# Semaphores, order and banks of the two narrow attentions in a four-block decoder kernel

**Trace summary.** The page is one execution under the profiler, slowest core; times in us unless marked ns, Lnnn a source line. Parts: engine busy times, 40 slices in busy tenths (PEclk is TensorE's granted clock), DMA queues, the critical chain, the costliest instruction groups (busy, mean ns, idle before and its releaser), DMA issues. The chain is left out here.

```text
span 908.3 us, 14657 instructions
## 1 busy us (share of the span) xinstructions
PE 755.4 (83%) x4650; PEld 628.6 (69%) x4650; DVE 579.6 (64%) x1490; ACT 419.6 (46%) x1279; POOL 400.3 (44%) x374
## 2 busy tenths in 40 slices
PE   5888479999899999996569999676647999996765
PEld 3566369999689998874457887354446888884754
DVE  6555566444599998884646776577745466666545
ACT  3655034445355555552135775486503456653211
POOL 6542221221276644432123775777432278874000
PEclk9555679999999999998879999656677999998668
DMA  6000001111000000000014442000010222200000
GB/s 250 2 1 1 24 12 48 35 35 47 1 1 1 2 6 1 1 1 0 7 30 136 137 142 95 0 2 1 1 34 25 83 93 71 77 29 0 1 0 24
DMA packets 14279, 33.13 MB, mean 36 GB/s; under 512 B 1744, under 2 KB 5864, under 8 KB 13952
## 3 DMA queue, kind: packets, MB, share of 16 engines
q1 hardware_dynamic: 14208, 32.26, 10.6%
HBM read 31.63 MB, written 0.62 MB: 36 GB/s over the span
## 5 line engine op out<-in xcount | busy, mean ns | idle before, releaser
L1227 PE MATMUL banks<-input_hi,weights_in_lo 128*128 128x512 f32 x296 | 126.1, 426 | 27.3 <-PEq L1505 14.1
L1227 PE MATMUL banks<-input_lo,weights_in_hi 128*128 128x512 f32 x296 | 121.3, 410 | 0.0
L1227 PE MATMUL banks<-input_hi,weights_in_hi 128*128 128x512 f32 x296 | 120.4, 407 | 0.0
L998 ACT ACTIVATE probabilities<-banks,neg_max 128x128 f32<-128x128 f32 x256 | 89.8, 376 | 55.4 <-ACTq L995 55.4
L1227 PEld LDWEIGHTS banks<-weights_out,hidden 128*128 128x128 f32 x864 | 100.5, 192 | 3.1 <-DVE hidden L2277 1.0
L1227 PE MATMUL banks<-weights_out,hidden 128*128 128x128 f32 x864 | 101.3, 275 | 0.7 <-ACT att_feat L1146 0.7
L1093 ACT ACTIVATE hidden<-banks,cols 128x512 f32<-128x512 f32 x80 | 54.6, 688 | 79.3 <-ACTq L1091 79.2
L696 POOL TENSOR_TENSOR rstd<-var_eps,neg_half 128x4 f32<-128x4 f32 x24 | 25.0, 1043 | 143.7 <-POOLq L695 132.4
L1227 PEld LDWEIGHTS banks<-input_hi,weights_in_lo 128*128 128x128 f32 x296 | 59.1, 200 | 41.9 <-issue 29.8
L821 POOL TENSOR_TENSOR hidden<-hidden,scratch 128x512 f32<-128x512 f32 x48 | 61.9, 1291 | 19.5 <-ACT hidden L1112 17.1
L1295 PE MATMUL banks<-identity,probabilities 128*128 128x128 f32 x256 | 58.1, 399 | 14.6 <-PEq L1293 14.5
(11 more groups left out here) (269 smaller groups left out, 1842.7 us busy)
## 6 DMA issues: line engine op xcount, KB each, us to landing
scratch<-cw_rows SPq DMA_DIRECT2D x19, 512.0 KB, 3.9
weights_out<-w_in SPq DMA_DIRECT2D x17, 256.0 KB, 3.0
weights_in<-w_in SPq DMA_DIRECT2D x8, 512.0 KB, 3.4
weights_in<-w_in SPq DMA_DIRECT2D x9, 256.0 KB, 3.1
weights_in<-w_in SPq DMA_DIRECT2D x16, 128.0 KB, 2.2
weights_out<-w_in SPq DMA_DIRECT2D x16, 128.0 KB, 2.2
wq<-w1q_in SPq DMA_DIRECT2D x1, 1024.0 KB, 4.7
wo<-w1o_in SPq DMA_DIRECT2D x1, 1024.0 KB, 6.8
```

The costliest lines, as they stand in the source:

```text
L998: act.activation(prob[:, n // 2 % 2, h, :], b8(n % 3)[:, i, :], ACT.Exp, bias=neg_max8[:, n % 4, i:i + 1], accum_out=z[:, n // 2 % 2, h:h ...
L1227: return pe.matmul(o, l, rh, start=start, stop=stop, **kw)
```

**Starting point.**

| | before |
|---|---|
| median of 3 runs | 912.75 us |
| profiled execution, its own time | 910.07 us |
| its span in the trace | 908.3 us |
| mean granted TensorE clock (1 is 2.4 GHz) | 0.855 |
| TensorE busy | 755.4 us (83%) |
| VectorE busy | 579.6 us (64%) |
| ScalarE busy | 419.6 us (46%) |
| GpSimd busy | 400.3 us (44%) |
| exponentials of the plain attention begin | 17.6 us |
| last exponentials of the pruned attention begin | 652.1 us |

**Computes.**

```python
def _L0_xattn_ref(q, k, v, ...):                     # the plain one
    wq = (q @ wq_w.T + wq_b).reshape(b, t, H, DH)    # likewise wk, wv
    scores = jnp.einsum('bthd,bshd->bhts', wq, wk) / jnp.sqrt(jnp.float32(DH))
    probs = jax.nn.softmax(scores, axis=-1)
    attn = jnp.einsum('bhts,bshd->bthd', probs, wv)
    return attn.reshape(b, t, d) @ wo_w.T + wo_b

def _pruned_attention(q, k, v):                      # in _L2_xattn_ref
    scores = jax.nn.softmax(jnp.einsum('bhqd,bhkd->bhqk', q, k) / math.sqrt(D_K), axis=-1)
    keep = int(S * PRUNE_KEEP)
    col_sum = jnp.sum(scores, axis=2)
    _, idx = jax.lax.top_k(col_sum, keep)
    mask = jnp.zeros((B, H, S), scores.dtype).at[..., idx].set(1.0)
    return jnp.einsum('bhqk,bhkd->bhqd', scores * mask[:, :, None, :], v)

x = x + _L0_xattn_ref(_layernorm(x), ctx_1024, ctx_1024, ...)
...
x = x + _L2_xattn_ref(_layernorm(x), ctx_1024, ctx_1024, ...)
```

**Change tried.** Semaphores of the two attentions are doubled, one for the plain and one for the pruned, and count upward: a stage waits for a count that it works out from its unit, nothing is lowered, and most signals come from the instruction itself and no longer from a separate one behind a wait. In the plain attention TensorE runs `values` ahead of `turn` within a step, and VectorE runs `scale_out` with lag 3 behind the maxima. In the pruned one, groups 2 and 3 turn and rank in bank 2 and put their outputs into bank 3, both free of scores by then; VectorE's order changes for the ranks of group 2, the copies of the last two outputs and the second copies; and the padding of the ranks moves off to the end of the rank before. The output projection uses banks 4 and 5 in place of 2 and 3. The diff is cut to its core; of the semaphore declarations a part is shown.

```diff
-        qk_ready = sem("qk_ready")
-        qk_free = sem("qk_free")
-        scores_done = sem("scores_done")
-        neg_max_ready = sem("neg_max_ready")
+        qk_ready = [sem("qk_ready_plain"), sem("qk_ready_pruned")]
+        scores_done = [sem("scores_done_plain"), sem("scores_done_pruned")]
...
                 def exps(it, n):
-                    act.wait_ge(neg_max_ready, 1)
-                    act.sem_inc(neg_max_ready, -1)
+                    act.wait_ge(neg_max_ready[prune], n + 1)
                     for i in range(8):
                         h = 8 * (n % 2) + i
                         act.activation(prob[:, n // 2 % 2, h, :], b8(n % 3)[:, i, :], ACT.Exp,
                                        bias=neg_max8[:, n % 4, i:i + 1],
-                                       accum_out=z[:, n // 2 % 2, h:h + 1]).then_inc(st.sem, st.one())
-                    act.wait_ge(st.sem, st.n)
-                    act.sem_inc(scores_free, 1)
-                    act.sem_inc(exps_done, 1)
-                    if not prune:
-                        act.sem_inc(probs_ready, 1)
+                                       accum_out=z[:, n // 2 % 2, h:h + 1]).then_inc(exps_done[prune], 1)
...
+                def second_free(n):
                     if n == 0:
                         pe.wait_ge(queries_ready, 2 * prune + 2)
-                    for part, done in ((0, probsT_done), (1, probsT_done_b)):
-                        pe.wait_ge(turn_free[part], 1)
-                        pe.sem_inc(turn_free[part], -1)
+                    elif not prune and n % 2 == 0:
+                        pe.wait_ge(out_copied[prune], n // 2)
+                    elif prune and 6 <= n < 14 and n % 4 == 2:
+                        pe.wait_ge(ranked_read, n // 4)
+                    elif prune and 6 <= n < 14 and n % 4 == 3:
+                        pe.wait_ge(v_kept_ready, n // 4)
+                    elif prune and n >= 8 and n % 4 == 0:
+                        pe.wait_ge(out_copied[prune], n // 4 - 1)
+                    else:
+                        pe.wait_ge(second_copied[prune], n)
+
+                def turn(it, n):
+                    if prune:
+                        pe.wait_ge(probs_ready, n + 1)
+                    else:
+                        pe.wait_ge(exps_done[prune], 8 * (n + 1))
+                    if n == 0:
+                        pe.wait_ge(queries_ready, 2 * prune + 2)
+                    else:
+                        pe.wait_ge(first_copied[prune], n)
+                    for part, done in ((0, first_turned), (1, second_turned)):
+                        if part == 1:
+                            second_free(n)
                         for i in range(4):
                             t = pe.transpose(b4(6 + part)[:, i, :],
                                              prob[:, n // 2 % 2, 8 * (n % 2) + 4 * part + i, :], ident[:, :])
-                        t.then_inc(done, 1)
...
                 def values(it, n):
-                    pe.wait_ge(probsT_ready, 2)
-                    pe.sem_inc(probsT_ready, -2)
-                    pe.wait_ge(v_ready, 1)
-                    pe.sem_inc(v_ready, -1)
-                    pe.wait_ge(inverse_wide_ready, 2)
-                    pe.sem_inc(inverse_wide_ready, -2)
-                    pe.wait_ge(turn_free[1], 1)
-                    pe.sem_inc(turn_free[1], -1)
+                    pe.wait_ge(inverse_wide_ready, n + 1)
+                    pe.wait_ge(v_ready[prune], n // 2 + 1)
+                    pe.wait_ge(second_copied[prune], n + 1)
...
+                def rank_bank(g):
+                    return bank[7] if g < 2 else bank[2]
+
+                def out_bank(g):
+                    return bank[7] if g < 2 else bank[3]
 
                 def turn_sums(it, n):
-                    pe.wait_ge(colsum_ready, 1)
-                    pe.sem_inc(colsum_ready, -1)
-                    pe.wait_ge(turn_free[1], 1)
-                    pe.sem_inc(turn_free[1], -1)
-                    pe.transpose(bank[7][0:2 * H, 0:P], col_sum[:, n // 4 % 2, :, :].rearrange("p b h -> p (b h)"),
+                    pe.wait_ge(colsum_ready, n + 1)
+                    if n // 4 < 2:
+                        pe.wait_ge(second_copied[prune], n + 3)
+                    elif n // 4 == 2:
+                        pe.wait_ge(exps_done[prune], 8 * 14)
+                    pe.transpose(rank_bank(n // 4)[0:2 * H, 0:P],
...
                 def values_kept(it, n):
-                    pe.wait_ge(v_kept_ready, 1)
-                    pe.sem_inc(v_kept_ready, -1)
-                    pe.wait_ge(turn_free[1], 1)
-                    pe.sem_inc(turn_free[1], -1)
+                    if n // 4 < 2:
+                        pe.wait_ge(second_copied[prune], n + 5)
+                    elif n // 4 == 3:
+                        pe.wait_ge(out_copied[prune], 3)
+                    pe.wait_ge(v_kept_ready, n // 4 + 1)
                     for at in range(2):
-                        m = head_outputs(bank[7][:, at * P:at * P + P], v_kept, probT_all[n // 4 % 2], at)
-                    m.then_inc(out_done, 1)
...
                                    (turn_kept, last, 6), (values_kept, last, 7)], UNITS, 1, lambda: None)
                 else:
                     pipelined(pe, [(scores, range(UNITS), 0), (rest_queries, (0,), 0),
-                                   (turn, range(UNITS), 2), (values, range(1, UNITS, 2), 3)], UNITS, 1, lambda: None)
...
+                                   (values, range(1, UNITS, 2), 3), (turn, range(UNITS), 2)],
+                              UNITS, 1, lambda: None)
...
+            def attention_output(prune, weight):
+                pe.wait_ge(out_copied[prune], 4 if prune else 8)
                 for b in range(NB):
-                    m = mm(b4(2 + b // 4)[:, b % 4, :], attT[:, b * P:(b + 1) * P], weight)
+                    m = mm(b4(4 + b // 4)[:, b % 4, :], attT[:, b * P:(b + 1) * P], weight)
...
                 def scale_out(it, n):
-                    dve.wait_ge(out_done, 1)
-                    dve.sem_inc(out_done, -1)
-                    dve.sem_inc(v_free, 1)
+                    dve.wait_ge(out_done[prune], n // 2 + 1)
                     at = n // 2 % 2
                     dve.tensor_copy(out_copy[:, at, :], bank[7][:, 0:P]).then_inc(st.sem, st.one())
                     dve.wait_ge(st.sem, st.n)
                     dve.tensor_tensor(attT[:, n // 2 * P:n // 2 * P + P], out_copy[:, at, :],
-                                      bank[7][:, 256:256 + P], ALU.mult).then_inc(st.sem, st.one())
-                    dve.wait_ge(st.sem, st.n)
-                    dve.sem_inc(turn_free[1], 1)
+                                      bank[7][:, 256:256 + P], ALU.mult).then_inc(out_copied[prune], 1)
 
                 def copy_out(it, n):
-                    dve.wait_ge(out_done, 1)
-                    dve.sem_inc(out_done, -1)
+                    dve.wait_ge(out_done[prune], n // 4 + 1)
                     at = (n // 2 - 1) * P
-                    dve.tensor_copy(attT[:, at:at + 2 * P], bank[7][:, 0:2 * P]).then_inc(st.sem, st.one())
-                    dve.wait_ge(st.sem, st.n)
-                    dve.sem_inc(turn_free[1], 1)
+                    dve.tensor_copy(attT[:, at:at + 2 * P], bank[7 if n < 8 else 3][:, 0:2 * P])\
+                        .then_inc(out_copied[prune], 1)
...
+                def pad(it, n):
+                    dve.memset(ranked[:, P:P + 8], PAD).then_inc(st.sem, st.one())
...
                 last = range(3, UNITS, 4)
                 if prune:
-                    pipelined(dve, [(inverse_sums, range(UNITS), 2), (keep_values, last, 7), (copy_out, last, 8),
-                                    (column_sums, range(UNITS), 4),
-                                    (lambda it, n: copy_part(n, 1, probsT_done_b), range(UNITS), 3),
-                                    (maxima, range(UNITS), 0), (rest_queries, (0,), 0), (rank, last, 5)],
-                              UNITS, 1, st.close)
+                    pipelined(dve, [(pad, (0,), 0), (inverse_sums, range(UNITS), 2), (rank, last[2:3], 6),
+                                    (keep_values, last, 7),
+                                    (copy_out, last[:2], 8), (copy_second, range(UNITS), 3),
+                                    (column_sums, range(UNITS), 4), (copy_out, last[2:], 8),
+                                    (maxima, range(UNITS), 0), (rest_queries, (0,), 0), (rank, last[:2], 5),
+                                    (rank, last[3:], 5)], UNITS, 1, st.close)
                 else:
-                    pipelined(dve, [(inverse_sums, range(UNITS), 2), (scale_out, range(1, UNITS, 2), 4),
-                                    (maxima, range(UNITS), 0), (rest_queries, (0,), 0),
-                                    (copy_both, range(UNITS), 2)],
-                              UNITS, 1, st.close)
-                dve.sem_inc(att_ready, 1)
```

(104 more changed lines are left out.)

91 lines of the change are left out of this document (31 added, 60 removed).

**Outcome.** New time over old: 0.9647, so faster.

The changed kernel takes 879.98 us (median of 4 runs, 877.0 to 880.4) against 911.48 us before (4 runs): a ratio of 0.9647, 95% interval 0.9617 to 0.9677, so 31.5 us less.

The account below looks back on a forecast made before the run. It took TensorE at half clock as nearly the bound of the plain attention, and VectorE, GpSimd and ScalarE chains for most pruned waits. 8 + 1.5 + 2 + 2 + 2.4 + 2.5, about 18 us, less 1.5: 912.75 to 896 us, range 887 to 904.

Parts of the forecast that it names:

- TensorE's wait ahead of `values`: Plain attention: with `values` ahead of the following unit's transposes, about 8 us of its 8.6 us in 7 waits goes.
- the end of the stage: Plain attention: second transposes no longer wait for `scale_out` (4.0 us in 4 waits); 1 to 2 us, summed as 1.5.
- The full clock may be granted for part of the stage: Plain attention: `values` and transposes follow without a gap, so TensorE may get full clock for part; 2 us.
- Upward counting: Pruned attention: shortens the links of chains over VectorE, GpSimd and ScalarE that make most waits; some 2 us.
- the last column sums: End of pruned attention: put ahead of the copy of group 2's output, ready when `values_kept` ends; 2.4 us.
- the last unit's inverse and turns: Pruned attention: inverse no longer behind the rank of group 2, last turns freed from bank 7; 2.5 us.
- The new waits: Allowance of 1.5 us taken off the summed gain for waits that the change itself brings.

**Why the prediction was wrong, and what the change does.**

**The main cause.** In the plain attention, TensorE ran at a granted clock of 0.50. With `values` ahead of `turn` the two follow each other without idle time, the clock is granted in full from about 31 to 65 us, and the stage is 26.7 of the 33.0 us between the two profiled spans. The upward counting is needed for it as well: it takes off VectorE's separate semaphore instructions, which would otherwise set the pace at full clock. With the change in full but 0.83 us of idle time put back between `values` and `turn`, the clock stays at 0.50, two units take 10.09 us in place of 6.20, and the stage ends 23.9 us later. The Trainium skill, in "TensorE: Matmul & The Clock Gate", section "What's actually happening", has TensorE's clock as half by default, with recent activity releasing it. The traces agree that a clock of 0.50 is left and regained with what TensorE does, but its busy share in the profile is no guide to it here: 9.17 of 10 us at 0.50 in that run, 8.47 of 10 us at 1.00 in the changed kernel. Which part of the work raises it stays open: with only the order changed, `values` and `turn` stood side by side from 28.27 us on, and `values` at 38.10 us still ran at the lower clock.

**Point by point.**

- That TensorE's wait ahead of `values` would be saved, 8 us: right in size. At half clock, two units take 10.49 us before; with the new order they take 10.09 us with the idle time put back, so 10.09 - 0.83 = 9.26 us without it, an estimate; over seven waits the difference is 8.6 us.
- That 1 to 2 us more come from the end of the stage, where second transposes had waited for `scale_out`, 4.0 us in 4 waits: this was a misreading. Two of the four waits, 1.84 and 1.28 us, stand at the start of the stage, ahead of the first transposes at 20.99 and 24.23 us, where no `scale_out` has run yet. Only one, 0.50 us at 95.14 us, stands ahead of second transposes behind `values`.
- "The full clock may be granted for part of the stage; I count 2 us for that": this step failed. The cause was named, and its term of the sum was far too small, with no row behind it. Idle time of 0.83 us in each two units, put back between `values` and `turn`, held the clock at 0.50 and ended the stage 23.9 us later; seven such gaps are 5.8 us, so the clock is some 18 us, an estimate, where 2 us were counted. I valued a doubled clock on a stage that TensorE bounds as a small bonus, where the rows at hand gave the next bounds: ScalarE busy for 5.8 and VectorE for 5.5 of 10 us, so that the stage could run at little more than 6 us for each 10.49.
- Upward counting was counted for 2 us, in the pruned attention alone. In the plain one it is worth 0.36 us for each two units at half clock (10.49 to 10.13 us, with the old order of `values` and `turn` put back into the changed kernel), but at full clock VectorE has next to no slack, and its semaphore instructions lengthen two units by 1.55 us, from 6.20 to 7.75, where the clock is full in both. With only the order changed, the clock rose and the projection still began at 93.12 us; with VectorE's old semaphore instructions put back into the changed kernel, it began at 87.91 us in place of 73.85, part of which is a lower clock. So the two halves of the change don't add: 7.4 us for the order alone, 5.0 us for the counting alone, 26.7 us together. This was missing from the sum, and it is why the clock's gain could be had in full.
- The pruned attention, 2 us for the counting, 2.4 us for the last column sums and 2.5 us for the last unit's inverse and turns, 6.9 us together: 7.4 us were measured. The last column sums, ahead of the copy of group 2's output, are ready when the values of that group end, as forecast: they are turned at 632.15 us with no wait, 3.50 us after those values begin, where it was 6.07. The 2 and the 2.5 us weren't measured apart.
- The new waits, 1.5 us: one came where it wasn't looked for. GpSimd no longer waits at the end of the pruned attention and splits the next weights during the last rank; VectorE's last step of the rank, 0.21 us before, takes 1.95 us beside GpSimd's 2.34 us tensor_tensor and ends with it. TensorE waits for it, so this costs 1.7 us, about what was counted. All seven profiled kernels with the changed pruned attention show it (1.88 to 1.96 us); in the two that leave the pruned attention as it was, where GpSimd's instruction comes later, the step takes 0.22 and 0.21 us.
- The rest of the kernel: 1.1 us slower in the profiled run, with the clock's phases falling otherwise; nothing was found in it.

**What to carry to other kernels.**

Where TensorE bounds a stage at a granted clock of 0.50, price the stage twice: once with the gap closed at that clock, and once at full clock, where the next engine's busy time is the floor. A short gap may cost far more than its own length: here seven gaps of 0.83 us, 5.8 us together, cost 23.9 us. And the cheapest test is filler work in the gap: if the kernel gets faster with it, the clock is the prize. Then look at the engine that becomes the bound, as semaphore instructions that cost 0.36 us for each two units beside a slow TensorE cost about 1.5 us beside a fast one.

**What the runs showed of the hardware.**

- Five useless transposes for each two units, 1.27 us of work on the busiest engine, made the kernel 0.9% faster, by the clock that they brought.
- A wait of VectorE for its own copy with a separate signal leaves 0.26 us of idle time between two copies of 128x512, and 0.35 us ahead of the reciprocal with the waits between. In the changed kernel, two such copies take 1.28 us together and the reciprocal starts 0.08 us ahead of their end. The Trainium skill, in "VectorE: DVE Perf Modes", section "The DRAIN you can't avoid", says that a semaphore after each of a chain of copies costs nothing extra. The changed kernel agrees, with a semaphore raised by each copy itself and 1.28 us for two. What costs is the wait for the copy's own end with a signal of its own behind it: with all such instructions back on VectorE, two units took 8.1 us in place of 6.20, in part by a lower clock.
- The last step of the rank, a tensor_scalar of 32x128 on VectorE, took 1.95 us beside a tensor_tensor of GpSimd where it took 0.21 us before, and ended 0.08 us after GpSimd's instruction. With the old order of `values` and `turn` put back into the changed kernel the two stood at other times and the same held: VectorE's step from 664.53 us for 1.88 us, GpSimd's from 664.00 for 2.34 us. "SBUF — State Buffer" in the Trainium skill, section "SBUF: two separate sides", has VectorE and GpSimd share a pair of ports, which is locked for a whole instruction by a GpSimd instruction or by one of VectorE in a mode that uses two ports, while the other blocks. The traces fit it; that it is this lock wasn't tested apart.
